# Transposing loads split per tile and gathered on one queue, and one transpose round moved into a matmul loop

### What does this kernel compute?

```python
h = layernorm(x)
q, k, v = split(h @ Wqkv + bqkv, 3)
q = q / norm(q); k = k / norm(k)
kv = sum over tokens of (k * v)            # one row of 1024
x = x + (q * kv) @ Wout + bout
z = layernorm(x)
h = gelu(z @ ternary(w1).T + b1)           # 1024 -> 4096
h = layernorm(h)
x = x + h @ ternary(w2).T + b2             # 4096 -> 1024
# ternary(w): clip(round(w * s), -1, 1) / s,  s = 1 / mean(|w|)
```

### Which lines change?

Three things change. In stage A, h1T is loaded per tile in eight transposes of 128 rows, instead of per two tiles in eight transposes of 256 rows, so their number goes from 128 to 256; tile j-2 follows the x load of tile j. In stage B all qT loads are issued from the SP queue, each ahead of the x load of the same tile, and ScalarE issues none. And the first of the two transpose rounds for tile j1+2 moves from behind y2_tile(j1) into its loop, ahead of step 28 of 32.

```diff
-            def h1t_half(jt):
+            def h1t_tile(jt):
                 gt = jt // 4
                 st = jt % 4
-                hg = jt // 2
-                sy.wait_ge(ah1w.h(0), 16 * (jt // 2 + 1))
-                sy.wait_ge(ah1w.h(1), 16 * (jt // 2 + 1))
-                if hg >= 4:
-                    sy.wait_ge(ah1t.h(hg % 4), 128 * (hg // 4))
+                sy.wait_ge(ah1w.h(jt % 2), 16 * (jt // 2 + 1))
+                if jt >= 4:
+                    sy.wait_ge(ah1t.h(jt % 4), 128 * (jt // 4))
...
-                                (gt % 2) * 4096 + c * 512 + (st + 2) * 128],
-                        in_=h1_d[jt * 128:(jt + 2) * 128, c * 128:(c + 1) * 128],
-                        transpose=True), hg)
+                                (gt % 2) * 4096 + c * 512 + (st + 1) * 128],
+                        in_=h1_d[jt * 128:(jt + 1) * 128, c * 128:(c + 1) * 128],
+                        transpose=True), jt)
...
-                    if j >= 3 and j % 2 == 1:
-                        h1t_half(j - 3)
-            h1t_half(4 * NG - 2)
+                    if j - 2 >= 0:
+                        h1t_tile(j - 2)
+            for jt in (4 * NG - 2, 4 * NG - 1):
+                h1t_tile(jt)
...
             for j in range(NT):
+                if j >= 1:
+                    sy.wait_ge(batt.h, 2 * j)
+                for c in range(8):
+                    bqt.inc(sy.dma_start(
+                        out=qT[:, c * 128:(c + 1) * 128],
+                        in_=qh_d[j * 128:(j + 1) * 128, c * 128:(c + 1) * 128],
+                        transpose=True), 16)
                 if j >= 2:
                     sy.wait_ge(bsqx.h, j - 1)
                 bx.inc(sy.dma_start(out=xbufB[:, (j % 2) * D:(j % 2 + 1) * D],
                                     in_=x_d[j * 128:(j + 1) * 128, :]), j)
-                if j % 2 == 0:
-                    if j >= 1:
-                        sy.wait_ge(batt.h, 2 * j)
-                    for c in range(8):
-                        bqt.inc(sy.dma_start(
...
-            def qt_issue(t):
-                sc.wait_ge(batt.h, 2 * t)
-                for c in range(8):
-                    bqt.inc(sc.dma_start(
-                        out=qT[:, c * 128:(c + 1) * 128],
-                        in_=qh_d[t * 128:(t + 1) * 128, c * 128:(c + 1) * 128],
-                        transpose=True), 16)
...
-            qt_issue(1)
             sc_front(0)
             sc_front(1)
             for p in range(NT // 2):
                 j0, j1 = 2 * p, 2 * p + 1
-                if j1 + 2 < NT:
-                    qt_issue(j1 + 2)
...
-                    hg = 2 * g + s // 2
-                    te.wait_ge(ah1t.h(hg % 4), 128 * (hg // 4 + 1))
+                    te.wait_ge(ah1t.h(s), 128 * (g + 1))
...
-            def y2_tile(j):
+            def y2_tile(j, zt_t=None):
...
                 for m in range(32):
+                    if m == 28 and zt_t is not None:
+                        zT_round(zt_t, 0)
...
                 y2_tile(j0)
-                y2_tile(j1)
+                y2_tile(j1, zt_t=(j1 + 2 if j1 + 2 < NT else None))
                 if j1 + 2 < NT:
-                    zT_round(j1 + 2, 0)
                     zT_round(j1 + 2, 1)
```

More of the change, by code:

```diff
@@ L323, in _ @@
                                     in_=x_d[j * 128:(j + 1) * 128, :]), j)
-                if j % 2 == 0:
-                    if j >= 1:
-                        sy.wait_ge(batt.h, 2 * j)
-                    for c in range(8):
-                        bqt.inc(sy.dma_start(
-                            out=qT[:, c * 128:(c + 1) * 128],
-                            in_=qh_d[j * 128:(j + 1) * 128, c * 128:(c + 1) * 128],
-                            transpose=True), 16)
             sy.wait_ge(bow.h, 16 * NT)
@@ L1106, in build_program @@
     }
-    dexpect = {"ax": 16 * NT, "ah1w": 16 * NT, "ah1t": 64 * NT,
+    dexpect = {"ax": 16 * NT, "ah1w": 16 * NT, "ah1t": 512 * NG,
                "aqw": 16 * NT, "wld": 16 * NLOADS,
```

### What did one profiled run look like?

One profiled execution on the slowest core, in us unless ns is written; L12 is line 12 of the kernel. 1 busy time (PEld: TensorE's weight loads), 2 busy tenths in 40 slices (PEclk: granted clock), 3 DMA queues, 4 the chain that ended last, 5 costly groups with the idle time before them and its releaser, 6 DMA issues.

```text
span 2780.4 us, 35286 instructions; the slowest of 8 cores (2750.8 to 2780.4 us)
## 1 busy us (share of the span) xinstructions
PE 1657.3 (60%) x10928; PEld 917.2 (33%) x10928; DVE 1010.7 (36%) x2702; ACT 771.6 (28%) x1313; POOL 118.1 (4%) x217
## 2 busy tenths in 40 slices
PE   0165555454455156676775765776767757657767
PEld 0022222121122124244343442442443434424434
DVE  0455644434343231522413324225224133242243
ACT  0123356665652003032122121220321221212211
POOL 2111111111100000000000000000000000000000
PEclk9987777777777577887887887888878878878889
DMA  9856535646533910000001001000000010010000
GB/s 137 208 156 192 163 120 175 189 138 180 148 106 83 181 32 28 31 20 27 20 24 35 20 23 35 20 20 30 21 27 20 24 35 20 23 35 20 12 16 16
DMA packets 199497, 195.36 MB, mean 70 GB/s; under 512 B 156308, under 2 KB 156309, under 8 KB 199319
## 3 DMA queue, kind: packets, MB, share of 16 engines
q0 software_dynamic: 31200, 92.34, 12.5%
q1 hardware_dynamic: 133376, 62.96, 9.4%
q10 hardware_dynamic: 34744, 37.83, 3.9%
HBM read 117.55 MB, written 50.33 MB: 60 GB/s over the span
## 4 chain that ended last, share of the span: by engine, by line
PE 48%; DVE 12%; issue 8%; ACT 8%; DMA 7%; ACTq 7%; DVEq 6%; SPq 4%; POOL 1%; POOLq 0%
PE py L689 18%; PE py L730 17%; PE pqkv L592 7%; ACTq L448 6%; DMA wstg<-w 5%; PE patt L671 2%; DVEq L805 2%; SPq L316 2%; DVE z1T L1062 1%; DVE outbuf L1046 1%; SPq L310 1%; DVEq L1053 1%; DVE kvtmp L846 1%; ACT qhat L381 1%; ACT khat L390 1%
## 5 line engine op out<-in xcount | busy, mean ns | idle before, releaser
L730 PE MATMUL py<-z1T,w1p 128*128 128x256 bf16 x4096 | 494.0, 286 | 287.3 <-ACT h4buf L499 285.8
L689 PE MATMUL py<-w2p,h4buf 128*128 128x512 bf16 x2048 | 559.9, 409 | 125.5 <-DVE outbuf L1054 124.1
L592 PE MATMUL pqkv<-wqkvp,h1T 128*128 128x512 bf16 x1536 | 401.1, 429 | 382.0 <-DVE qkvb L835 329.4
L730 PEld LDWEIGHTS py<-z1T,w1p 128*128 128x128 bf16 x4096 | 390.4, 102 | 391.5 <-issue 291.9
L592 PEld LDWEIGHTS pqkv<-wqkvp,h1T 128*128 128x128 bf16 x1536 | 162.8, 108 | 619.6 <-issue 483.5
L1004 DVE TENSOR_TENSOR h4sq<-h4buf 128x128 bf16<-128x128 bf16 x1024 | 223.2, 225 | 309.7 <-PE psumSQ L698 277.6
L499 ACT ACTIVATE h4buf<-py,beta1c 128x256 bf16<-128x256 f32 x512 | 241.1, 474 | 241.0 <-PE py L730 240.7
L1062 DVE CAST z1T<-pzT 128x128 bf16<-128x128 f32 x256 | 56.6, 283 | 592.7 <-PE pzT L710 592.7
L698 PE MATMUL psumSQ<-onesb,h4sq 128*128 128x1 bf16 x1024 | 167.5, 164 | 84.8 <-DVE h4sq L1004 84.8
L698 PEld LDWEIGHTS psumSQ<-onesb,h4sq 128*128 128x128 bf16 x1024 | 105.0, 103 | 232.7 <-issue 128.6
L695 PE MATMUL psumSQ<-onesb,h4buf 128*128 128x1 bf16 x1024 | 175.2, 171 | 0.0
(11 more groups left out here) (125 smaller groups left out, 1267.5 us busy)
## 6 DMA issues: line engine op xcount, KB each, us to landing
wstg<-w POOLq DMA_DIRECT2D x128, 512.0 KB, 6.3
xbufA<-x SPq DMA_DIRECT2D x32, 512.0 KB, 4.9
xbufB<-x SPq DMA_DIRECT2D x32, 512.0 KB, 3.3
out<-outbuf ACTq DMA_DIRECT2D x32, 512.0 KB, 2.7
h1scr<-h1buf ACTq DMA_DIRECT2D x32, 256.0 KB, 5.1
qhscr<-qhat ACTq DMA_DIRECT2D x32, 256.0 KB, 2.3
wqkvp<-wqkv POOLq DMA_DIRECT2D x8, 768.0 KB, 26.6
wq1scr<-qod POOLq DMA_DIRECT2D x16, 256.0 KB, 3.1
```

Source lines behind the costliest of these rows:

```text
L592: mm = te.matmul(out=pq[i % 4][:, :], lhsT=h1T[:, (g % 2) * 4096 + c * 512 + s * 128: (g % 2) * 4096 + c * 512 + (s + 1) * 128], rhs=wqkvp ...
L689: mm = te.matmul(out=py2[:, hh * 512:(hh + 1) * 512], lhsT=h4m, rhs=w2p[:, m * D + hh * 512:m * D + (hh + 1) * 512], start=(m == 0), stop= ...
L730: mm = te.matmul(out=py1[m % 2][:, :], lhsT=w1p[:, c * H + m * 128:c * H + (m + 1) * 128], rhs=z1T[:, c * 256:(c + 1) * 256], start=(c == ...
```

### How fast was the old version?

| before | |
|---|---|
| median of 3 runs | 2781.68 us |
| profiled execution, its own time | 2781.99 us |
| span of its slowest core | 2780.4 us |
| spans of the 8 cores | 2750.8 to 2780.4 us |
| busy: TensorE, VectorE, ScalarE | 60%, 36%, 28% |
| stage A, first to last QKV matmul | 139.5 to 870.2 us |
| mean granted TensorE clock, 140 to 876 us | 0.75 |
| mean granted TensorE clock, 1180 to 2780 us | 0.83 |

### What was predicted before the run?

The prediction took ScalarE, not TensorE, as the path at a pair's start in stage B. From 2782 us it took 124 (qT move), 12 (transpose round) and 3 (stage A), giving 2643 us, range 2610 to 2680 us.

### What happened to the run time?

New time over old: 0.9435, so faster.

The changed kernel takes 2626.06 us against 2781.45 us (medians of ten runs each). The ratio of the times is 0.9435, with a 95% interval from 0.9418 to 0.9453, so it is faster by 5.6%, some 155 us. In some executions the cores of one die, or of both, ran slower at a lower clock; medians hold all runs, ratios and intervals leave such runs out.

The account below looks back on a forecast made before the run.

Parts of the forecast that it names:

- The mechanism: Stage B, pair's start: without eight qT transposes issued ahead of it on ScalarE, the Square can start 8.3 us earlier.
- No price for SP: Stage B: qT issue on SP, 10.3 us, lies beside 29 us of matmuls and is needed only afterwards, so no cost.
- The term of 124 us for the qT move: Stage B: Square 8.3 us earlier in each of 15 pairs, 124 us; about 10.6 us of the wait stays.
- The term of 12 us for the earlier transpose round: Stage B, pair's tail: four transposes and evacuation leave the chain, transposes join the loop; 12 us net over 15 pairs.
- the 0.8 us of the forecast: Stage B: net gain per pair from the earlier transpose round, 0.26 + 0.90 us off the tail less transposes added to the loop.
- its 3 us: Stage A: first matmul waits for one tile instead of two, which may give back up to some 10 us; 3 counted.
- 159 us by the forecast's sum: Stage A: doubled h1T issue on SP, 128 x 1.24 us more, taken as hidden inside 733 us.
- the strongest way to the other side: Stage A: doubled issue delays x loads, all 159 us reach the path, 2802 us; slower by over 2% had chance 0.01.

### Why was the prediction right, and where its sizes were off?

The forecast was 2643 us, from 2610 to 2680 us; the measured 2626 us lie inside. The main cause is the one it named. ScalarE's instruction list carried eight DMA transposes of q, 10.3 us of issue time, between the store of one tile and the layer norm of the next one. The Gelu, and so the PSUM buffers of the first feed-forward matmul, waited behind them. With these loads moved to SP's queue and nothing else changed, the kernel took 2629.7 us, a ratio of 0.9451, against 0.9435 for the whole change.

- **The mechanism held to 0.2 us.** The forecast said that the Square, with which ScalarE opens the layer norm, starts 8.3 us earlier in each pair. In the traces the distance from the residual sum's start to the Square fell from 9.48 to 1.31 us with the qT loads moved alone (8.17 us) and to 1.32 us with the whole change. With four of the eight transposes put back on ScalarE it was 4.24 us, 2.9 us more. That is the four issues, 4 x 1.29 us, less the 2.24 us in which ScalarE had nothing else to do until the sum was ready. Half the issues cost about a third of the whole, so it is the issue time beyond the slack that costs, not the number of transposes.
- **No price for SP: right.** The forecast put no cost on issuing these loads from SP. SP issues the same eight transposes in 10.1 us, from 1648.5 to 1658.7 us in the pair shown, most of it beside TensorE's wait for the Gelu; the matmuls that need them start at 1690.0 us, behind the 29 us of the pair's first block. TensorE waits for qT for 13.3 us in all, in two waits, against 13.4 us in two before.
- **The term of 124 us for the qT move was too small.** Alone it brings about 153 us (5.5% of 2781 us). The wait itself shrank as forecast: TensorE's time behind the Gelu fell from 285.8 to 163.1 us over all pairs. But of one pair's 109.2 - 99.0 = 10.2 us only 8.2 us are the shorter wait. The other 2.1 us are TensorE running the rest of the pair, from the first Gelu to the last matmul, in 81.5 instead of 83.6 us: the same matmuls, with 17.9 instead of 23.0 us of that stretch at half clock (the whole pair has 23.9 instead of 37.6 us at half clock). The forecast took what TensorE does outside the wait as fixed, and that step failed.
- **The term of 12 us for the earlier transpose round was wrong in both settings.** Alone it brought about 47 us (ratio 0.9831): VectorE's chain starts earlier, and the rest of the pair runs in 81.7 instead of 83.6 us, with 17.9 instead of 23.0 us of it at half clock. On top of the qT move it brought nothing that the runs resolve (0.9451 to 0.9435, the intervals overlap; the loop over pairs takes 1477.1 against 1477.7 us, medians of the eight cores). The chain starts 1.55 us earlier in both, about twice the 0.8 us of the forecast. With the qT move in place, the rest of the pair grew by 1.6 us (81.54 to 83.18 us), and the pair has 27.3 instead of 23.9 us at half clock. The two gains do not add up.
- **Stage A: hidden, as said; its 3 us are not resolved.** The forecast took the doubled issue time on SP as hidden, with 3 us back for the earlier first matmul. With h1T loaded per tile and nothing else changed the ratio was 0.9995 (0.9969 to 1.0021), so within some 9 us of no change. The doubled issue time on SP, 159 us by the forecast's sum, is hidden, and the strongest way to the other side, 2802 us, is thereby ruled out. The first QKV matmul starts 15.9 us earlier (120.9 instead of 136.8 us, on the same core in the kernel before and in the changed one), but little of that reaches the end. Tile 0's transposes now stand ahead of the x load of tile 3, which goes out at 110 instead of 104 us, and VectorE's list has that tile's statistics ahead of the evacuation of tile 0 (the sums that empty PSUM). So this evacuation starts at 137.4 instead of 140.4 us, and the last QKV matmul at 864.4 instead of 865.4 us. Whether the forecast's 3 us came, the runs cannot tell.
- **The total came close partly by offsetting errors:** the qT term too small by some 29 us, the round's too large by 8 to 12 us on top of the qT move, and stage A's 3 us not seen.

What stays open is why the stretches at half clock lie where they do. One of them, 3.4 us behind TensorE's wait of 1.14 us ahead of y2_tile(j0), is there in the kernel before and in nearly all pairs of the changed kernel, and is missing with the qT move alone and with the transpose round alone, though the wait is the same in all four. With that wait filled by four extra matmuls the stretch went in both kernels, and y2_tile(j0) got shorter. The kernel before then took 0.7% less (ratio 0.9928). In the changed kernel a pair stayed at 99.0 us, and its time at half clock rose from 27.3 to 30.7 us in other places.

### What carries over to other kernels?

An engine that computes and issues DMAs does both from one list. Each transpose took 1.27 to 1.29 us of ScalarE's list, and on SP 1.23 us for 128 rows as against 1.24 us for 256. So a batch of eight ahead of the work that feeds TensorE is a wait of up to 10 us, which the trace shows as the engine's idle time ending on "issue". Move such issues to a queue that computes nothing, or count the slack: only the issue time beyond what the engine would have waited anyway is paid. And size a shorter TensorE wait by the whole loop's period, with the clock in it, since two changes that each gain alone need not add up.

### What did the runs show of the hardware?

The granted clock changed what the qT move and the transpose round were worth, as told above. In the changed kernel, after waits of 1.14 and 0.61 us on VectorE, it fell to 0.50 (1.2 GHz) for 3.41 us in the midst of dense matmuls, and two 128x512 matmuls in a row took 1.01 instead of 0.59 us. With the first wait filled it stayed at 1.00 there. With the qT move alone it stayed at 1.00 behind the same two waits, so such waits do not bring the fall about by themselves. The Trainium skill, on its page "TensorE: Matmul & The Clock Gate", section "A second HAM failure mode: psum-queue depth-cycling", says of another kernel that short idle times between groups of matmuls came so often that the clock went up and down between its two levels, although the median matmul ran at full rate. This trace agrees in that: the clock goes up and down here too, and these 128x512 matmuls take 377 ns in the median and 634 ns at most.

The pair times settled at 109.2, 105.8, 102.4 and 99.0 us: equal steps of 3.4 us, with 107.5 us (pairs alternating between 106.6 and 108.5 us) with the wait filled in the kernel before. The 9.7 us taken off the wait by the whole change came out as 10.2 us a pair, the 8.2 us of the qT move alone also as 10.2 us, and the 2.9 us put back with four transposes on ScalarE as 3.4 us. Why the loop settles in such steps no run here shows.
